# A two-layer decoder with routed experts, one core: merged loads on two queues, three row scatters ahead of an inverse root, the last ranks one tile later

## The chip, the core and the metric

The kernel runs on one core of a Trainium2 chip. A core has TensorE (PE; its weight loads are PEld), VectorE (DVE), ScalarE (ACT), GpSimd (POOL) and SyncE (SP), which issues transfers. The metric is the device time of one execution in microseconds (us), lower is better. The times are the median of runs; the profile is one execution, recorded by itself.

## What is computed

x is 2048 rows (32 sequences of 64) of 128 numbers. Cut to what matters:

```python
qk = jnp.einsum('bsd,btd->bst', x, k)                    # 512 keys, the same for all
x = _layernorm(x + softmax(qk * scale[:, None, :]) @ v)  # scale: 4 rows of x per sequence
qh, kh = _rope(x @ Wq), _rope(ctx @ Wk)                  # 16 heads of 8
score = jnp.where(mask == 0, -10000.0, qh @ kh.T / math.sqrt(8))
x = _layernorm(x + softmax(score) @ (ctx @ Wv) @ Wo + bo)
probs = softmax(x @ router_W + router_b)                 # 8 experts, only the best is used
h = relu(x @ W1[best] + b1[best])                        # 128 -> 512 -> 128
x = _layernorm(x + probs[best] * (h @ W2[best] + b2[best]))
```

## The kernel before

The rows are 16 tiles of 128 (NT = 16), two sequences each. The kernel has two parts.

**Attention.** `pipeline(slot)` (L342) runs 21 slots. In slot s, six stages work on six tiles: a on tile s (scores against the 512 keys, softmax, attention over v, first sum), p on tile s-1 (first layer norm, queries and keys with rope), q on s-2 (values and scores of the cross attention), r on s-3 (transposed scores, exponentials, attention), w on s-4 (output matrix, second sum, second layer norm, giving x2), c on s-5 (transpose of x2, router logits). Each engine has its own `slot` function, written out by hand, and runs its instructions in that order; semaphores tie the engines together. The names of PE's pieces: the keys' scores are L514, the transposes of the probabilities p L576, the attention over v L600, the query matmuls L583, the scores of stage q L436. POOL does each inverse root of a layer norm in two instructions (`root`, L1165 to L1169; `root2` is the one of stage w), and the sum behind the rope products (L1212). DVE does the rope products (L849). ScalarE makes `kbd` out of that sum (L729), and stage q's scores wait for it.

**Sorting.** Rows are sorted by expert into 23 pages of 128 rows (FT = 23) in a table in HBM named `pages`. This goes in three batches of tiles, 0 to 7, 8 to 12, 13 to 15 (`BATCHES`). For each, DVE picks the expert of each row (`choose`), PE counts ranks (`rank(b)`), DVE makes the row's place (`new_pages`, `rows_of`, ending in `place_i`, L1026), and POOL writes each tile's rows there by an indirect transfer (`scatter(t)`, L1223). The table is filled with blank rows beforehand by one transfer of SP (L401).

**Experts.** `expert_pipeline` (L347) then runs over the 23 pages: SP loads a page (L416, `xs`), PE transposes it (L613), ScalarE copies it and the weights of the page's expert (L742, L749), PE does the two layers (L622, L635), DVE and ScalarE the rest, POOL writes the result rows. The first six pages (EARLY) are known after two batches; their loads wait for the 13 scatters of these (L413).

**Loads.** All go over SP in order: keys, x of tile 0 (four transfers: `xt`, `xk`, two of `scale_bc`), the identity, v, the other constants, then slot by slot x of the next tile, and `ct` and mask of the tile. Slot 0 adds nine transfers of weights and biases, slots 2 to 5 two experts each (four transfers per expert), slot 7 the blank rows.

`keep_warm` (L425) issues a matmul on zeros whose result nobody reads. At the end of the attention part, x2 of tile 15 goes through the logits; then ScalarE does `exp_logits`, loads the table for the square root (L774) and starts on the experts.

## Time and profile before

| what | us |
|---|---|
| median of 3 runs | 231.33 (229.87 to 232.13) |
| the profiled execution, its own time | 231.74 |
| its span | 229.9 |
| PE busy | 199.4 (87% of the span) |
| DVE busy | 177.4 (77%) |
| ACT busy | 116.3 (51%) |
| POOL busy | 89.1 (39%) |
| mean granted clock of PE, share of full speed | 0.926 |

The span runs from the first to the last recorded instruction; some 1.8 us of the time lie around it. Busy PE time holds waiting inside the pipelined matmuls too, so it says less than the chain of waits does. Times in rows are from the span's start.

### The profile page before, as it was taken

Reading aid. Unit: us, or ns where it says so; the run is one execution under the profiler, and the core shown is the slowest. Engines: PE = TensorE matmul, PEld = TensorE weight load, DVE = VectorE, ACT = ScalarE, POOL = GpSimd, SP = SyncE. Lnnn points to the kernel's source line nnn. Section 1 sums busy time; section 2 is a strip of 40 time slices with the busy share of each in tenths; the row PEclk is TensorE's granted clock in tenths of the full one; section 3 lists DMA queues with packets and bytes.
Section 4 is the critical chain, followed back from the end, with each engine's and each line's share of the span. In section 5 each row is a group of like instructions: output and inputs, shape, how many; then the busy total and the mean of one; then the engine's idle time right before and its main releaser. Section 6 shows DMA issues by size and latency. Waiting matters only on the chain. (4 is left out here: it accounts for less than half of the span.)

```text
span 229.9 us, 6800 instructions
## 1 busy us (share of the span) xinstructions
PE 199.4 (87%) x2199; PEld 148.8 (65%) x2199; DVE 177.4 (77%) x579; ACT 116.3 (51%) x331; POOL 89.1 (39%) x161
## 2 busy tenths in 40 slices
PE   6498799999999899999999997985549999999930
PEld 2165585686686585685685683754217999999920
DVE  0146867888888878978999989689936999999960
ACT  2214544564654554554555552532016888888810
POOL 1024322432522522432422456551733245554551
PEclk9979999999999999999999997699555999999995
DMA  5833577787169512122112010010112133311100
GB/s 148 252 82 78 133 225 230 192 216 219 51 165 160 126 37 77 37 64 82 46 49 74 16 43 0 26 46 3 37 35 66 42 97 96 79 36 32 33 14 0
DMA packets 25809, 19.78 MB, mean 86 GB/s; under 512 B 6679, under 2 KB 20764, under 8 KB 25776
## 3 DMA queue, kind: packets, MB, share of 16 engines
q1 hardware_dynamic: 24528, 17.25, 29.5%
q0 software_dynamic: 1248, 2.12, 2.8%
q8 instruction: 18, 0.29, 0.6%
q14 instruction: 15, 0.12, 0.2%
HBM read 15.70 MB, written 4.10 MB: 86 GB/s over the span
## 5 line engine op out<-in xcount | busy, mean ns | idle before, releaser
L1167 POOL TENSOR_SCALAR ve<-mv 128x1 f32<-128x1 f32 x32 | 6.2, 193 | 76.0 <-DVE mv L842 46.4
L1230 POOL DMA_INDIRECT out<-res,xs x23 | 22.4, 972 | 22.9 <-DVE res L1152 21.4
L824 DVE TENSOR_REDUCE sc_max<-ps_sc 128x16 f32<-128x1024 f32 x16 | 19.6, 1222 | 12.7 <-PE ps_sc L436 12.7
L693 ACT ACTIVATE p_sb<-s_sb,s_nmax 128x512 f32<-128x512 f32 x16 | 11.5, 721 | 28.4 <-DVE s_nmax L801 28.4
L436 PE MATMUL ps_sc<-kbd,qkt 32*64 32x256 f32 x256 | 21.6, 406 | 4.8 <-ACT kbd L729 2.7
L729 ACT ACTIVATE kbd<-qkt,cst 128x128 f32<-128x128 f32 x64 | 20.4, 390 | 9.7 <-POOL qkt L1212 9.7
L635 PE MATMUL ps_sc<-w_sb,ht_sb 128*128 x184 | 24.6, 277 | 0.2 <-issue 0.2
L685 ACT ACTIVATE pbt<-ps_bt 128x512 f32<-128x512 f32 x32 | 17.5, 595 | 11.3 <-PE ps_bt L473 11.3
L635 PEld LDWEIGHTS ps_sc<-w_sb,ht_sb 128*128 128x128 f32 x184 | 22.6, 194 | 0.4 <-issue 0.4
L1223 POOL DMA_INDIRECT pages<-x,place_i x16 | 16.1, 1008 | 12.5 <-DVE place_i L1026 8.5
L514 PE MATMUL ps_s<-kt_sb,xt 128*128 128x512 f32 x32 | 18.4, 658 | 1.6 <-DMA scale_bc<-in_x_scale 1.6
L831 DVE TENSOR_TENSOR sd_sb<-ps_sc,sc_max 128x1024 f32<-128x1024 f32 x16 | 19.4, 1210 | 0.1
L600 PE MATMUL ps_pt<-v_sb,pt_sb 128*128 128x128 f32 x128 | 18.1, 287 | 1.1 <-ACT pt_sb L711 1.1
L1169 POOL TENSOR_TENSOR rstd<-ve,half_neg 128x1 f32<-128x1 f32 x32 | 18.0, 562 | 2.7
L473 PE MATMUL ps_bt<-cst,sd_sb 128*128 128x128 f32 x128 | 17.9, 285 | 0.0
L600 PEld LDWEIGHTS ps_pt<-v_sb,pt_sb 128*128 128x128 f32 x128 | 16.4, 200 | 1.8 <-ACT pt_sb L711 1.8
L749 ACT COPY near<-near_sb 128x644 f32 x23 | 16.8, 729 | 1.0 <-DVE xb L1123 0.9
L436 PEld LDWEIGHTS ps_sc<-kbd,qkt 32*64 32x64 f32 x256 | 7.1, 132 | 14.6 <-ACT kbd L729 11.0
L1212 POOL TENSOR_TENSOR qkt<-rope_cs 128x256 f32<-128x256 f32 x16 | 11.7, 732 | 11.8 <-DVE rope_cs L849 11.8
L711 ACT COPY pt_sb<-ps_pt 128x512 f32<-128x512 f32 x16 | 9.4, 587 | 13.1 <-PE ps_pt L576 13.1
L473 PEld LDWEIGHTS ps_bt<-cst,sd_sb 128*128 128x128 f32 x128 | 15.7, 155 | 0.0
L860 DVE TENSOR_SCALAR x<-r,mv,rstd 128x128 f32<-128x128 f32 x16 | 10.4, 649 | 6.7 <-POOL rstd L1169 6.7
(175 smaller groups left out, 474.7 us busy)
## 6 DMA issues: line engine op xcount, KB each, us to landing
scale_bc<-in_x_scale SPq DMA_DIRECT2D x32, 128.0 KB, 3.1
near_sb<-in_w SPq DMA_DIRECT2D x8, 256.0 KB, 3.5
w_sb<-in_w SPq DMA_DIRECT2D x8, 256.0 KB, 3.9
pages<-blank SPq DMA_DIRECT2D x1, 1495.0 KB, 11.5
xs<-pages SPq DMA_DIRECT2D x23, 65.0 KB, 1.9
xt<-in_x_t SPq DMA_DIRECT2D x16, 64.0 KB, 2.1
xk<-in_x_tok SPq DMA_DIRECT2D x16, 64.0 KB, 2.6
ct<-in_ctx_t SPq DMA_DIRECT2D x16, 64.0 KB, 1.9
```

What stands on the lines that cost most here:

```text
L436: mm = nc.tensor.matmul(ps_sc[n * S:(n + 1) * S, cols], qkt[q.place][rows, n * S:(n + 1) * S], kbd[q.place][rows, n].rearrange("p h k -> p ...
L473: mm = nc.tensor.transpose(ps_bt[:, h * P:(h + 1) * P], sd_sb[r.place][:, 2 * h:2 * h + 2, :].rearrange("p h k -> p (h k)"), ident)
L514: nc.tensor.matmul(ps_s[:, :], xt[a.place][:, :], kt_sb[:, :], start=True, stop=True).then_inc(s_ready, 1)
L600: mm = nc.tensor.matmul(ps_o, pt_sb[:, t * P:(t + 1) * P], v_sb[:, t, :], start=(t == 0), stop=(t == TB - 1))
L635: mm = nc.tensor.matmul(ps_y[y.place % 2], ht_sb[y.place % 2][:, f * P:(f + 1) * P], w2_sb[:, bass.ds(expert * (FB * D) + f * D, D)], star ...
L685: nc.scalar.activation(pbt[:, n * BANK:(n + 1) * BANK], ps_bt[:, n * BANK:(n + 1) * BANK], ACT.Exp).then_inc(bt_copied, 1)
L729: mm = nc.scalar.activation(kbd[p.place][:, :, h, :], qkt[p.place][:, P:2 * P].rearrange("p (n k) -> p n k", n=2), ACT.Copy, scale=cst[:, ...
L749: nc.scalar.copy(near[x.place % 2][:, :], near_sb[:, bass.ts(expert, NEAR)]).then_inc(near_copied, 1)
L824: nc.vector.tensor_reduce(sc_max[:, :], ps_sc[:, :].rearrange("p (h k) -> p h k", k=S), AX.X, ALU.max).then_inc(scmax_ready, 1)
L831: nc.vector.tensor_tensor(sd_sb[q.place][:, :, :], ps_sc[:, :].rearrange("p (h k) -> p h k", k=S), spread(sc_max[:, :], 2, [P, HEADS, S]), ...
L1169: nc.gpsimd.tensor_tensor(rstd[:, :], ve[:, :], half_neg[:, :], ALU.pow).then_inc(rstd_ready, 1)
L1230: pool.indirect_dma_start(out, bass.IndirectOffsetOnAxis(xs[done.index][:, D:D + 1].bitcast(U32), 0), res[done.place][:, :], None, bounds_ ...
```

## The change

Six things change.

1. Loads are merged: `xk` and `scale_bc` of a tile are one array of 640 columns with the scale already repeated for each row (`x_and_scale`), the seven weight matrices one (`w_sb`), the two biases one (`bias_bc`). Waits follow: PE's keys' scores wait for `xt` and the keys alone, the transposes of p for the identity alone, the attention over v for v alone.
2. At the start ScalarE's queue issues `x_and_scale` of tile 0 and the identity; SP issues keys, xt0 and v. The other constants now come after the weights, in slot 0.
3. Experts are loaded one in each of slots 2 to 9, and the blank rows by 23 transfers in slots 8 to 10.
4. In slots 0 and 1 the order changes: the keys' scores of tile 1 and DVE's work on them go into slot 0, the transposes of p(1) ahead of stage p; the memsets of `vz` go to DVE's start. One `keep_warm` less at the start, one more in slot 18, one less in slot 20.
5. On POOL, three of the five scatters of the second batch stand ahead of root2(14), two behind it.
6. On PE, `rank` of the last batch stands behind the transpose of the first page.

```diff
@@ sync
-                load(xt[a.place][:, :], x_t[:, bass.ts(a.index, P)], x_in[a.place])
-                load(xk[a.place][:, :], x_tok[bass.ts(a.index, P), :], x_in[a.place])
-                for n in range(2):
-                    load(scale_bc[a.place][n * S:(n + 1) * S, :],
-                         x_scale[bass.ds(a.index * 2 + n, 1), :].to_broadcast([S, T]), x_in[a.place])
+                load(xt[a.place][:, :], x_t[:, bass.ts(a.index, P)], xt_in[a.place])
+                load(xs_in_sb[a.place][:, :], x_and_scale[bass.ts(a.index, P), :], x_in[a.place])
...
-                if a and a.index == STAGES + 1:
-                    sp.wait_ge(blank_ready, 1)
-                    sp.dma_start(pages.rearrange("(j p) c -> p j c", p=P),
-                                 spread(blank[:, :], 1, [P, FT, ROW])).then_inc(blanked, 16)
+                    if a.index == 0:
+                        load(w_sb[:, :], weights, proj_in)
+                        load(bias_bc[:, :], biases.to_broadcast([P, D + E]), proj_in)
+                        load(cst[:, C_COS:], consts[:, C_COS:], consts_in)
+                    if 2 <= a.index < 2 + E:
+                        load_expert(a.index - 2)
+                    for j in range(FT):
+                        if a.index == STAGES + 2 + j // 8:
+                            sp.wait_ge(blank_ready, 1)
+                            sp.dma_start(pages[j * P:(j + 1) * P, :], blank[:, :]).then_inc(blanked, 16)
 
             load(kt_sb[:, :], attn_kt, keys_in)
-            load_first(Tile(0, 0))
-            load(ident, consts[:, C_ID:C_ID + P], consts_in)
-            load(v_sb[:, :, :], attn_v, consts_in)
-            load(cst[:, C_COS:], consts[:, C_COS:], consts_in)
+            load(xt[0][:, :], x_t[:, 0:P], xt_in[0])
+            load(v_sb[:, :, :], attn_v, values_in)
@@ scalar
+            act.dma_start(xs_in_sb[0][:, :], x_and_scale[0:P, :]).then_inc(x_in[0], 16)
+            act.dma_start(ident, consts[:, C_ID:C_ID + P]).then_inc(ident_in, 16)
             act.wait_ge(pool_setup, 2)
@@ tensor
+                if a and a.index != 1:
+                    keys_scores(a)
+                if a and a.index == 0:
+                    keep_warm(1, ps_bt[:, 0:BANK])
+                    keys_scores(Tile(0, 1))
+                if a and a.index == 1:
+                    keep_warm(1, ps_bt[:, 0:BANK])
...
-                if w and not r or c and not w:
+                if w and not q:
                     keep_warm(1, ps_bt[:, 0:BANK])
 
             def expert_slot(x, h, y, done):
+                if x and x.index == 1:
+                    rank(NB - 1)
...
             pe.wait_ge(idle_set, 1)
-            keep_warm(2, ps_bt[:, 0:BANK])
+            keep_warm(1, ps_bt[:, 0:BANK])
             pe.wait_ge(keys_in, 16)
             pipeline(slot)
 
-            rank(NB - 1)
@@ vector
+                if a.index == 0:
+                    scale_scores(Tile(0, 1))
+                    negate_max(Tile(0, 1))
...
             nc.vector.memset(idle_sb[:, :], 0.0).then_inc(idle_set, 1)
+            for n in range(2):
+                cp = nc.vector.memset(vz[n][:, :, :], 0.0)
+            cp.then_inc(setup_done, 1)
@@ gpsimd
                     if p:
                         rope_sum(p)
+                    if r and not q:
+                        for t in range(BATCHES[1][0], BATCHES[1][0] + 3):
+                            scatter(t)
                     if w:
                         root2(w)
                     if p:
                         for t in range(4, BATCHES[0][1]):
                             scatter(t)
-                if r and not q:
-                    for t in range(*BATCHES[1]):
-                        scatter(t)
+                    if r and not q:
+                        for t in range(BATCHES[1][0] + 3, BATCHES[1][1]):
+                            scatter(t)
...
                 if t == 0:
-                    pool.wait_ge(blanked, 16)
+                    pool.wait_ge(blanked, FT * 16)
```

PE's row at the start of the program, before:

```order
L428 MATMUL ps_bt<-idle_sb 128x512 x2
L514 MATMUL ps_s<-kt_sb,xt0 128x512
L428 MATMUL ps_bt<-idle_sb 128x512
L576 MATMUL ps_pt<-cst,p_sb 128x128 x4
L600 MATMUL ps_pt<-v_sb,pt_sb 128x128 x4
L514 MATMUL ps_s<-kt_sb,xt1 128x512
L428 MATMUL ps_bt<-idle_sb 128x512
L538 MATMUL ps_p<-ct0,w_qk 128x128 x2
L545 MATMUL ps_p<-cst,x1_0 128x128
L576 MATMUL ps_pt<-cst,p_sb 128x128 x4
L583 MATMUL ps_p<-x1t,w_qk 128x128 x2
L600 MATMUL ps_pt<-v_sb,pt_sb 128x128 x4
```

The same place in the changed kernel (its own line numbers: L424 is keep_warm, L512 the keys' scores, L506 the transposes of p, L608 the attention over v, L548 the keys of the cross attention, L557 the transpose of x1, L589 the query matmuls):

```order
L424 MATMUL ps_bt<-idle_sb 128x512
L512 MATMUL ps_s<-kt_sb,xt0 128x512
L424 MATMUL ps_bt<-idle_sb 128x512
L512 MATMUL ps_s<-kt_sb,xt1 128x512
L506 MATMUL ps_pt<-cst,p_sb 128x128 x4
L608 MATMUL ps_pt<-v_sb,pt_sb 128x128 x4
L424 MATMUL ps_bt<-idle_sb 128x512
L548 MATMUL ps_p<-ct0,w_sb 128x128 x2
L506 MATMUL ps_pt<-cst,p_sb 128x128 x4
L557 MATMUL ps_p<-cst,x1_0 128x128
L589 MATMUL ps_p<-x1t,w_sb 128x128 x2
L608 MATMUL ps_pt<-v_sb,pt_sb 128x128 x4
```

The scores of tile 1 moved ahead of the transposes of p(0), and the transposes of p(1) ahead of x1's.

POOL's row from the root of tile 13 on (L1167 and L1169 are one root, L1223 the scatters), before:

```order
L1167 TENSOR_SCALAR ve2<-mv2 128x1
L1169 TENSOR_TENSOR rstd2<-ve2,half_neg 128x1
L1167 TENSOR_SCALAR ve2<-mv2 128x1
L1169 TENSOR_TENSOR rstd2<-ve2,half_neg 128x1
L1223 DMA pages<-x2,place_i 2944x130 x5
L1167 TENSOR_SCALAR ve2<-mv2 128x1
L1169 TENSOR_TENSOR rstd2<-ve2,half_neg 128x1
L1223 DMA pages<-x2,place_i 2944x130 x3
```

The same in the changed kernel (L1189 and L1191 the root, L1248 the scatters):

```order
L1189 TENSOR_SCALAR ve2<-mv2 128x1
L1191 TENSOR_TENSOR rstd2<-ve2,half_neg 128x1
L1248 DMA pages<-x2,place_i 2944x130 x3
L1189 TENSOR_SCALAR ve2<-mv2 128x1
L1191 TENSOR_TENSOR rstd2<-ve2,half_neg 128x1
L1248 DMA pages<-x2,place_i 2944x130 x2
L1189 TENSOR_SCALAR ve2<-mv2 128x1
L1191 TENSOR_TENSOR rstd2<-ve2,half_neg 128x1
L1248 DMA pages<-x2,place_i 2944x130 x3
```

Three scatters moved ahead of the root of tile 14, and two stayed between it and the root of tile 15.

SP's row of slot 8 in the changed kernel; before, this slot had no expert and no blank rows:

```order
L365 DMA ct0<-in_ctx_t 128x128
L365 DMA mk0<-in_mask 128x64
L365 DMA near_sb<-in_w1 128x512
L365 DMA near_sb<-in_b1 128x4
L365 DMA near_sb<-in_b2 128x128
L365 DMA w2_sb<-in_w2 128x512
L400 DMA pages<-blank 128x130 x8
L365 DMA xt0<-in_x_t 128x128
L365 DMA x_and_scale0<-in_x_and_scale 128x640
```

The x loads that slot 9 issues, for tile 10, stand behind an expert's four loads and eight transfers of blank rows.

## Rows read from the trace of the kernel before

**Rows 1.** The page: granted clock of PE in 40 slices, tenths of full speed.

```profile
PEclk9979999999999999999999997699555999999995
```

**Rows 2.** The chain of waits, end of the span: start us, us, engine, tile, line.

```profile
168.46 0.20 POOL ve L1167
...
169.34 0.36 DVE x L860
...
174.57 1.22 PE ps_s L622 x4
...
179.69 0.45 PE ps_s L622 x4
```

**Rows 3.** The timeline of the start: start us, us, engine, line, operation [idle before].

```profile
1.45 3.54 PE L428 MATMUL ps_bt<-idle_sb 128*128 128x512 f32 x4 [1.45 <-DVE idle_sb L1156]
...
5.98 1.10 PE L514 MATMUL ps_s<-kt_sb,xt 128*128 128x512 f32 x2 [1.00 <-DMA scale_bc<-in_x_scale]
...
10.18 0.66 PE L576 MATMUL ps_pt<-cst,p_sb 128*128 128x128 f32 x4 [2.25 <-DMA cst<-in_consts]
...
11.51 2.07 PE L600 MATMUL ps_pt<-v_sb,pt_sb 128*128 128x128 f32 x8 [0.68 <-ACT pt_sb L711]
...
15.98 0.34 DVE L807 TENSOR_SCALAR x<-r,mv,rstd 128x128 f32<-128x128 f32 x1
...
16.43 1.50 DVE L813 MEMSET vz<- 128x768 f32 x2
...
18.18 0.68 DVE L849 TENSOR_TENSOR rope_cs<-ps_p,cst 128x512 f32<-128x512 f32 x1
```

**Rows 4.** Transfers of the start: size, us to landing; then two windows, GB/s last.

```profile
kt_sb<-in_attn_kt SPq DMA_DIRECT2D x1, 256.0 KB, 2.6
...
0.00:5.75 5.75, 3.54 (x4) 1.17 (x4) 0.48 (x1) 1.49 (x2) 0.67 (x10) 1.00 0.52 148
5.75:11.50 5.75, 2.61 (x8) 1.10 (x8) 1.02 (x4) 1.40 (x3) 0.00 (x0) 0.99 0.85 251
```

**Rows 5.** The timeline of slots 7 to 9, PE and SP, and the page's DMA issues.

```profile
65.19 0.43 SPq L401 DMA_DIRECT2D pages<-blank  x1
...
68.49 1.12 PE L514 MATMUL ps_s<-kt_sb,xt 128*128 128x512 f32 x2
...
68.84 2.09 SPq L360 DMA_DIRECT2D xt<-in_x_t  x1
...
77.74 1.13 PE L514 MATMUL ps_s<-kt_sb,xt 128*128 128x512 f32 x2 [0.63 <-DMA scale_bc<-in_x_scale]
...
pages<-blank SPq DMA_DIRECT2D x1, 1495.0 KB, 11.5
```

**Rows 6.** The timeline from 157 to 176 us: places, roots, scatters, first page loads.

```profile
157.15 0.20 DVE L1026 TENSOR_REDUCE place_i<-place_e 128x5 uint32<-128x40 f32 x1
...
161.16 0.19 POOL L1167 TENSOR_SCALAR ve<-mv 128x1 f32<-128x1 f32 x1 [4.74 <-DVE mv L842]
...
165.87 0.18 DVE L842 BATCH_NORM_AGGREGATE mv<-st 128x2 f32<-128x6 f32 x1
...
166.12 0.99 POOL L1223 DMA_INDIRECT pages<-x,place_i  x1 [0.30 <-issue]
...
166.81 0.31 DVE L1095 TENSOR_SCALAR page_row_i<-page_row 128x17 int32<-128x17 f32 x1
...
167.42 0.97 POOL L1223 DMA_INDIRECT pages<-x,place_i  x1 [0.30 <-issue]
...
170.87 6.26 SPq L416 DMA_DIRECT2D xs<-pages  x6
...
175.04 0.18 DVE L1026 TENSOR_REDUCE place_i<-place_e 128x3 uint32<-128x24 f32 x1
...
176.03 1.03 POOL L1223 DMA_INDIRECT pages<-x,place_i  x1 [6.72 <-DVE place_i L1026]
```

**Rows 7.** Instructions on the tile pages: duration in ns, least, median and greatest.

```profile
L1223 POOL DMA_INDIRECT pages<-x,place_i x16: 969/976/1205, 134.6 to 178.6; - x16
```

More of the change, by code:

```diff
@@ L502, in attend, with transpose_p, keys_scores @@
                 mm.then_inc(bo_ready, 1)
+            def transpose_p(a):
+                if a.index == 0:
+                    pe.wait_ge(ident_in, 16)
+                pe.wait_ge(p_ready, a.done)
+                wait_before(pe, r1_ready, a)
+                for t in range(TB):
+                    mm = nc.tensor.transpose(ps_pt[:, t * P:(t + 1) * P], p_sb[:, t * P:(t + 1) * P], ident)
+                mm.then_inc(pt_ready, 1)
+            def keys_scores(a):
+                pe.wait_ge(xt_in[a.place], a.landed)
+                wait_before(pe, s_scaled, a)
+                nc.tensor.matmul(ps_s[:, :], xt[a.place][:, :], kt_sb[:, :], start=True,
+                                 stop=True).then_inc(s_ready, 1)
             def slot(a, p, q, r, w, c):
@@ L542, in slot @@
                     score_rows(q, (1, 3)).then_inc(sc_ready, 1)
+                if a and a.index == 1:
+                    transpose_p(a)
                 if p:
@@ L568, in slot @@
                     pe.wait_ge(ao_ready, w.done)
[L569 to L577 removed]
+                    nc.tensor.matmul(ps_wo(w), ao[:, :], w_o, start=True, stop=True).then_inc(wo_ready, 1)
+                if a and a.index != 1:
+                    transpose_p(a)
                 if p:
@@ L656, in _, with copy_p @@
         def _(act):
+            def copy_p(a):
+                act.wait_ge(pt_ready, a.done)
+                wait_before(act, o_ready, a)
+                nc.scalar.copy(pt_sb[:, :], ps_pt[:, :]).then_inc(pt_copied, 1)
             def copy_rank(b):
```

111 lines of the change are left out of this document (46 added, 65 removed).

## Prediction

> **What bounds the kernel now.** I read the page's clock line first, then the chain of waits, then the timeline at three places. The clock line [rows 1] reads 9 over most of the span, 7 in the slice from 11.5 us, 7 and 6 from 138 to 149, and 5 from 161 to 178. So TensorE, which is busy nearly everywhere, runs three stretches wholly or partly at its lower level of 1.2 GHz. The reader is to see that the chain has three different parts. The start, until the first scores at about 21 us, is a serial chain with little beside it [rows 3]. Then 13 slots of about 8.6 us each are bound by VectorE and TensorE together; loads only matter there if they come late, which happens once [rows 5]. The turn from attention to experts, 157 to 175 us, is a serial chain over GpSimd, VectorE, TensorE and ScalarE [rows 2, 6]. The experts then are TensorE alone. The change works on the start, on that one late load, and on the turn.
>
> **The start.** Three things in order. First, keys_scores(0) begins at 5.98 [rows 3], when the last of six loads of SP has landed. Now it needs only the keys and xt0, the first two of SP; x_and_scale0 comes over ScalarE's queue. The keys alone took 2.6 us from their issue at 0.73 [rows 4], and xt0 follows 0.47 later, so undisturbed it could begin at 3.5. But keys (256 KB), xt0 (64) and x_and_scale0 (320) now move together, 640 KB. The core moved 148 GB/s times 5.75 us, 851 KB, in its first 5.75 us, which is 170 GB/s from the issue at 0.73, and 251 GB/s in the next 5.75 [rows 4]. At 170, 640 KB are in at 4.5; at 251 the 3.5 of the keys holds. I take 4.15, nearer to the slow end, as the start of a transfer counts fully here. That matmul pair will be cold, since only one keep_warm (two passes of 0.88 us, by the 3.54 us for four [rows 3]) stands ahead of it, with a gap behind. Cold it takes 1.77 us instead of 1.10, so it ends at 5.9 against 7.08: 1.2 us earlier, and so are scores, maximum and exponential.
>
> The Trainium skill, in "DMA: Bandwidth & Descriptors", section "Issuing engines are not separate DMA queues", says that a second issuing engine saves only issue time, since all transfers share the same 16 DMA engines. That speaks for 4.15 and against 3.5, a difference of 0.65 us in this term; no row of this trace shows two issuing queues at the start.
>
> Second, the transposes of p(0) start at 10.18, having waited 2.25 us for constants [rows 3]. The identity now comes by itself, early. What is late next is TensorE's own row: keep_warm and keys_scores(1) now stand ahead of transpose_p(0), 5.9 + 1.77 + 1.77 = 9.4 if all cold, 8.5 if the higher level returns on the way. The exponential wasn't last before, and it too comes 1.2 earlier. From the transposes to the attention over v it is 1.33 us, and that takes 2.07 cold, as before [rows 3], or about half of it warm. It ends at 10.9 (8.5 + 1.33 + 1.05) to 12.8 (9.4 + 1.33 + 2.07), against 13.58. I take 11.7, near the middle: gain 1.9, bounds 0.8 and 2.7.
>
> Third, from there x1(0) came 2.40 us later, at 15.98 [rows 3]. VectorE did the scores of tile 1 in between; those are now done before, and I take 2.1. Then two memsets of vz (1.50 us together, 16.43 to 17.93) and the small ones stood ahead of the rope products, which started at 18.18, 2.20 behind x1(0). The memsets go to a time when VectorE is idle, and transpose_p(1) no longer stands ahead of the query matmuls. The trace has no row for this order: the 2.20 can stay (if the query matmuls were as late as the memsets) or lose 1.50. I take 1.8, nearer to the 2.20, as x1's transpose, its copy and the query matmuls remain a chain. So the rope products start at 11.7 + 2.1 + 1.8 = 15.6, against 18.18. **Gain of the start 2.6 us, bounds 0.8 and 4.0.** The scores of tile 0 hang on them through qkt and kbd. The merged weights and the constants (the start loads 2.4 MB all told) are in by about 12, since 2.3 MB had moved by 11.5 before [rows 4], ahead of their users at 12 to 14.
>
> **The late load.** One transfer of blank pages, 1495 KB, is issued at 65.19 and takes 11.5 us [rows 5]. Behind it xt for tile 9 needs 2.09 us to be issued alone, and its matmul at 77.74 waits 0.63 for the load. Now there are 23 transfers of 65 KB in slots 8 to 10, 8 of them behind each slot's expert load. At 0.43 to 0.47 us each their issue spreads over 3.7 us and moves some 140 GB/s, about the 130 that the one transfer reached, so little piles up. A slot is 8.62 us (68.49 to 77.74, less the wait), and 65.19 lies 5.3 into its slot. In slots 8 and 9 the expert's four loads go out from +5.3 to +7.2 and the blanks to +10.9, so the next x loads leave 2.3 us into the next slot, where 6.3 us are left; before the blanks such a load had to land in 8.3. **Gain 0.6 us, bounds 0.6 and a loss of 5 (a rival below).** Merged loads in the other slots and experts spread over eight slots gain nothing, as nobody waits for a load there.
>
> **The turn.** In before, place_i of batch 1 ends at 157.35 [rows 6], GpSimd is idle until root2(14) at 161.16 and then issues five scatters, the last two at 166.12 and 167.42, 1.30 apart, so the first near 162.2. root2(15) stands behind them: it starts at 168.46 [rows 2], though its input was there at 166.05 [rows 6], and x2(15) starts at 169.34. Now three scatters go into the idle time. A first scatter starts 0.81 us behind its place_i (176.03 against 175.22 [rows 6]), so 158.2; the third ends at 158.2 + 1.30 + 1.30 + 0.97 = 161.8. root2(14) starts at 161.85, 0.7 later than before, and x2(14) is 0.6 late. VectorE's row behind it has no slack up to the page rows, which ended at 167.12 [rows 6] and now end at 167.7. The last two scatters run 162.9 to 165.2. root2(15) has its input at 166.65 and is done at 167.6. So x2(15) starts at 167.75: gain 1.6 us. The whole 2.2 us that it waited is the upper bound, when x2(14) is not late.
>
> What is late next? The loads xs<-pages began at 170.87, 3.45 behind the start of the last scatter (167.42) [rows 6]; now at 164.2 + 3.45 = 167.7, and the first lands some 1.9 later. So the first xs transposes, which now run ahead of rank(2), hide beside x2(15) and the logits. ScalarE's chain (exp_logits, table load, near) follows x2(15) as before, and the first expert matmul moves from 174.57 [rows 2] to 173.0. The rank moves behind one transpose that waits for nothing, and costs nothing; if xs0 landed only at 171, rank and GpSimd's last scatters would slip with it. **Gain 1.6 us, bounds 0.9 and 2.2.**
>
> **The clock behind the turn.** The first expert matmuls are cold, 1.22 us for four, and warm 0.45 [rows 2]; the clock line rises just after 178 [rows 1], some 4.1 us after 174.57. The keep_warm right ahead of the logits' end, which made TensorE busy from 171, is gone; the one added in slot 18 stands ahead of six nearly idle us and won't hold the clock. The other cold stretches lasted about 3.4 us (a 7 in one slice of 5.75) and some 7 us (7 and 6, near 141) [rows 1]. I take 5.1 us instead of 4.1, at half speed: **loss 0.5 us, bounds a gain of 0.4 and a loss of 1.4** (3.4 and 7 us).
>
> **Sum.** -2.6 - 0.6 - 1.6 + 0.5 = -4.3 us. The profiled execution took 231.74 (span 229.9), so 227.4; the median of the runs shown is 231.33, 0.4 lower, so on its scale 227.0, 1.9% faster. A measurement of this kernel tells about 1% from no change.
>
> **Rivals.**
> (a) The start stays cold. With a single keep_warm TensorE idles ahead of the keys and stays at the lower level until past L600(0); its attention ends at 12.8 and the start gains 1.5 instead of 2.6, and the clock behind the turn takes its upper loss of 1.4: 227.0 + 1.1 + 0.9 = 229.0. For it: fewer idle matmuls at both places. Against it: between 5.9 and 9.4 the row has no hole.
> (b) Scatters and VectorE get in each other's way. The page row op of 166.81 took 0.31 us and ended at 167.12, with the scatter that began at 166.12 and ended at 167.11 [rows 6]; scatters range from 0.97 to 1.21 us [rows 7]. If each of the three early ones takes 0.24 more, root2(14) and all behind it slip 0.7: 227.7. The Trainium skill, "SBUF — State Buffer", section "Who interferes with whom", has it that GpSimd and VectorE in a 2-port mode take a shared port pair in turn, the second blocked until the first ends. By that rule, the trace agrees at 166.81; in 158 to 162 VectorE has one small op of that kind, so the cost there is small.
> (c) Slower: the blank pages starve the x loads. If the x loads behind 8 blanks land as late after their issue as xt at 68.84 did (7.5 us, to 76.3), they come 2.3 + 0.5 + 7.5 = 10.3 us into a slot of 8.6, and each of two slots waits the 1.7 and, as loads behind them slip too, up to 2.2; with the 0.6 not gained that is +5.0: 232.0, slower than before. It decides from 6.2 us of landing on. Against it: the pile of 1.5 MB that made the 7.5 is never there.
> (d) The stretch near 141, cold for some 7 us, falls elsewhere or not at all. It starts when TensorE sat idle for a moment and costs at most 3.4 us; the runs of before differ by 2.3. That gives 224.8, with a luckier start.
>
> **Chances.** Forecast 0.55 (225.6 to 228.4), (a) 0.14, (b) 0.10, (c) 0.04, (d) 0.17. The range for 8 in 10 runs from 224.6 to 229.2. Faster by over 1% (below 229.0): the forecast, (b), (d) and half of (a), 0.88; within 1% 0.09; slower by over 1% 0.03.
>
> **What would show it.** Right: keys_scores(0) near 4.2, transposes of p(0) near 9, rope products near 15.6, no wait for a load after 20 us, root2(14) near its input plus 0.8 and root2(15) no longer behind a scatter, x2(15) 1.6 us earlier after the shift of the start, the first expert matmul likewise. Wrong: a first matmul at 5 or later, the rope products still behind 17, keys_scores of tiles 10 and 11 waiting for loads, the late xs pages (from the seventh on) now holding TensorE, or a cold stretch of over 6 us in the experts.

## The result and the profile of the changed kernel

The changed kernel takes **227.33 us** (median of 4 runs, 227.02 to 227.53), the kernel before, beside it on the same chip, 231.73 us (229.87 to 233.06). The ratio is 0.986, with a 95% interval from 0.982 to 0.991. The profiled execution took 227.02 us, its span is 225.2 us, against 229.9 before.

The prediction was 227.0 us, so the sum came out. Its parts did not all come out: the start gave half of what was forecast, and a shorter stretch at the lower clock, which was a rival and no part of the sum, made up for it by luck.

The page's clock line of the changed kernel, to be read against [rows 1]:

```profile
PEclk9999999999999999999999999799755999999985
```

The 7 in the slice from 11.5 us is gone, and near 141 one slice below 9 is left of two. The stretch at 5 behind the turn is there as before.

The start in the timeline (start us, us, engine, line, operation, idle before). L512 is the keys' scores, L506 the transposes of p, L608 the attention over the values:

```profile
5.25 2.04 PE L512 MATMUL ps_s<-kt_sb,xt 128*128 128x512 f32 x2 [1.74 <-DMA xt<-in_x_t]
7.09 1.91 PE L424 MATMUL ps_bt<-idle_sb 128*128 128x512 f32 x2
...
8.80 1.74 PE L512 MATMUL ps_s<-kt_sb,xt 128*128 128x512 f32 x2
...
10.38 0.60 PE L506 MATMUL ps_pt<-cst,p_sb 128*128 128x128 f32 x4
...
14.96 0.36 DVE L824 TENSOR_SCALAR x<-r,mv,rstd 128x128 f32<-128x128 f32 x1 [1.07 <-POOL rstd L1191]
...
16.88 0.69 DVE L860 TENSOR_TENSOR rope_cs<-ps_p,cst 128x512 f32<-128x512 f32 x1 [1.21 <-PE ps_p L589]
```

The first scores start 0.73 earlier than in [rows 3] (5.98) and not 1.8, since TensorE waited 1.74 us for the loads. They take 2.04 instead of 1.10, so they end 0.2 later than before. The transposes of p(0) wait for no constants any more, but start at 10.38 (before 10.18), because two slow pairs stand ahead of them. x1(0) is 1.02 earlier, the rope products 1.30.

The turn, POOL and VectorE, answering to [rows 2, 6]:

```profile
154.00 0.20 DVE L1042 TENSOR_REDUCE place_i<-place_e 128x5 uint32<-128x40 f32 x1
...
157.62 0.97 POOL L1248 DMA_INDIRECT pages<-x,place_i  x1 [0.30 <-issue]
...
158.66 0.19 POOL L1189 TENSOR_SCALAR ve<-mv 128x1 f32<-128x1 f32 x1
...
159.53 0.34 DVE L871 TENSOR_SCALAR x<-r,mv,rstd 128x128 f32<-128x128 f32 x1 [0.50 <-POOL rstd L1191]
...
161.09 0.97 POOL L1248 DMA_INDIRECT pages<-x,place_i  x1 [0.30 <-issue]
...
163.51 0.19 POOL L1189 TENSOR_SCALAR ve<-mv 128x1 f32<-128x1 f32 x1 [1.46 <-DVE mv L853]
...
164.38 0.35 DVE L871 TENSOR_SCALAR x<-r,mv,rstd 128x128 f32<-128x128 f32 x1
...
169.45 1.23 PE L632 MATMUL ps_s<-xst,near 128*128 128x128 f32 x4 [1.12 <-ACT near L763]
```

L1248 is a scatter, L1189 the first half of a root, L871 x2 and L632 the first expert matmul. The third scatter ends 0.07 ahead of root2(14), which no longer finds GpSimd idle: x2(14) waits 0.50 for it. The root of tile 15 now waits for VectorE (1.46), no longer behind a scatter. From place_i to x2(15) it is 10.4 us, against 12.2 before.

The stretch at the lower clock near 141, in windows of 2 us (columns: PE, PEld, DVE, ACT, POOL busy with counts, granted clock, DMA share, GB/s). Before:

```profile
138.00:140.00 2.00, 0.66 (x8) 0.11 (x2) 1.84 (x6) 1.25 (x4) 0.82 (x3) 1.00 0.00 0
140.00:142.00 2.00, 1.92 (x20) 1.03 (x20) 1.93 (x8) 0.03 (x1) 1.60 (x4) 0.79 0.00 0
142.00:144.00 2.00, 2.00 (x19) 1.08 (x12) 1.90 (x7) 0.60 (x3) 1.66 (x2) 0.50 0.10 33
144.00:146.00 2.00, 2.00 (x11) 2.00 (x12) 0.72 (x2) 0.35 (x2) 0.41 (x1) 0.50 0.10 33
146.00:148.00 2.00, 2.00 (x31) 1.62 (x29) 1.93 (x7) 1.17 (x3) 1.48 (x3) 0.51 0.00 0
```

And in the changed kernel:

```profile
136.00:138.00 2.00, 0.66 (x8) 0.11 (x2) 1.86 (x6) 1.27 (x4) 0.82 (x3) 1.00 0.00 0
138.00:140.00 2.00, 1.94 (x21) 1.05 (x22) 1.93 (x8) 0.01 (x1) 1.59 (x4) 0.99 0.00 0
140.00:142.00 2.00, 2.00 (x14) 1.55 (x15) 1.90 (x7) 0.95 (x4) 1.67 (x2) 0.50 0.10 33
142.00:144.00 2.00, 2.00 (x14) 1.91 (x13) 1.28 (x4) 0.25 (x1) 0.82 (x2) 0.66 0.10 33
144.00:146.00 2.00, 1.66 (x52) 0.95 (x50) 1.97 (x6) 1.99 (x6) 1.64 (x4) 1.00 0.04 8
```

In both, TensorE is idle for 1.3 of 2 us (busy 0.66) when no new tile comes in, and a stretch at 1.2 GHz follows. It is some 6.8 us long before and 3.4 after (the time below 1.00, summed over windows of 0.5 us).

So that runs can be compared, I cut each profile at the same five instructions; a difference of starts in two rows of the timeline is one cell (the differences are taken before rounding). "A" is the start of x1(0), "B" from there to the last keys' scores, "C" from there to the last query scores, "D" from there to x2(15), "E" from there to the first expert matmul, "F" from there to the end of the span:

| kernel | A | B | C | D | E | F | span |
|---|---|---|---|---|---|---|---|
| before | 15.98 | 113.52 | 19.92 | 19.92 | 5.23 | 55.3 | 229.9 |
| changed | 14.96 | 112.55 | 18.77 | 18.10 | 5.07 | 55.8 | 225.2 |
| difference | -1.02 | -0.97 | -1.15 | -1.82 | -0.16 | +0.5 | -4.6 |

### The profile page after: what moved, and what is told of

Same layout as the page of the kernel before. It is cut to its first block and busy times, and to the rows that moved or that the text cites. A ratio compares the mean times of both kernels' runs of the same rounds, so it can differ in the third digit from the quotient of the medians.

```text
span 225.2 us, 6795 instructions
## 1 busy us (share of the span) xinstructions
PE 196.1 (87%) x2197; PEld 146.9 (65%) x2197; DVE 177.4 (79%) x579; ACT 115.8 (51%) x331; POOL 89.0 (40%) x161
## 5 line engine op out<-in xcount | busy, mean ns | idle before, releaser
L1189 POOL TENSOR_SCALAR ve<-mv 128x1 f32<-128x1 f32 x32 | 6.1, 191 | 70.8 <-DVE mv L853 42.3
L432 PE MATMUL ps_sc<-kbd,qkt 32*64 32x256 f32 x256 | 21.1, 398 | 5.2 <-ACT kbd L743 3.2
L707 ACT ACTIVATE p_sb<-s_sb,s_nmax 128x512 f32<-128x512 f32 x16 | 11.5, 720 | 22.4 <-DVE s_nmax L818 22.4
L1248 POOL DMA_INDIRECT pages<-x,place_i x16 | 16.2, 1013 | 13.6 <-DVE place_i L1042 10.0
L512 PE MATMUL ps_s<-kt_sb,xt 128*128 128x512 f32 x32 | 19.3, 689 | 1.7 <-DMA xt<-in_x_t 1.7
L1191 POOL TENSOR_TENSOR rstd<-ve,half_neg 128x1 f32<-128x1 f32 x32 | 17.9, 560 | 2.7
L608 PE MATMUL ps_pt<-v_sb,pt_sb 128*128 128x128 f32 x128 | 17.1, 276 | 1.0 <-ACT pt_sb L669 1.0
L469 PE MATMUL ps_bt<-cst,sd_sb 128*128 128x128 f32 x128 | 17.3, 279 | 0.0
L608 PEld LDWEIGHTS ps_pt<-v_sb,pt_sb 128*128 128x128 f32 x128 | 15.5, 192 | 1.4 <-issue 1.0
L811 DVE CUSTOM_DVE_ANT_0 s_sb<-ps_s,x_and_scale 128x512 f32<-128x512 f32 x16 | 10.4, 648 | 6.7 <-PE ps_s L512 6.6
L469 PEld LDWEIGHTS ps_bt<-cst,sd_sb 128*128 128x128 f32 x128 | 15.2, 152 | 0.0
```

What stands on the lines that cost most here:

```text
L432: mm = nc.tensor.matmul(ps_sc[n * S:(n + 1) * S, cols], qkt[q.place][rows, n * S:(n + 1) * S], kbd[q.place][rows, n].rearrange("p h k -> p ...
L469: mm = nc.tensor.transpose(ps_bt[:, h * P:(h + 1) * P], sd_sb[r.place][:, 2 * h:2 * h + 2, :].rearrange("p h k -> p (h k)"), ident)
L512: nc.tensor.matmul(ps_s[:, :], xt[a.place][:, :], kt_sb[:, :], start=True, stop=True).then_inc(s_ready, 1)
L608: mm = nc.tensor.matmul(ps_o, pt_sb[:, t * P:(t + 1) * P], v_sb[:, t, :], start=(t == 0), stop=(t == TB - 1))
L1191: nc.gpsimd.tensor_tensor(rstd[:, :], ve[:, :], half_neg[:, :], ALU.pow).then_inc(rstd_ready, 1)
L1248: pool.indirect_dma_start(pages, bass.IndirectOffsetOnAxis(place_i[:, t:t + 1], 0), x2[:, t, :], None, bounds_check=FT * P - 1, oob_is_err ...
```

## The experiments

The kernels were timed in groups, each group on one chip together with the kernel before. A ratio is to the kernel before of the same group; differences in us between kernels of different groups are less sure than that.

### The scatters: taken out, alone, and one fewer

undo_scatters leaves all five scatters behind root2(14) in the changed kernel; its edit is shown. scatters_alone is the other way round, the kernel before with the reordering only (these lines the other way, at their place in the old code):

```diff
-                    if r and not q:
-                        for t in range(BATCHES[1][0], BATCHES[1][0] + 3):
-                            scatter(t)
                     if w:
                         root2(w)
...
-                        for t in range(BATCHES[1][0] + 3, BATCHES[1][1]):
+                        for t in range(*BATCHES[1]):
```

> The changed kernel with all five scatters of the second batch behind root2(14) again. Theory: the change's gain at the turn is this edit. From the end of place_i of batch 1 to the start of x2(15) it was 11.99 us in the kernel before and is 10.18 in the changed one; here it is 12.0 again (11.8 to 12.2), x2(15) waits about 2.2 us for its root, and the time is 1.8 us above the changed kernel's (1.4 to 2.2, clock apart). Rival: the gain comes from the rank's new place or the merged loads; then the stretch stays below 11.

> The kernel before with nothing but the three scatters ahead of the second-last inverse root. Theory: from the last query scores to x2(15) it takes 18.1 us and not 19.9 (the changed kernel: 18.10; the changed kernel without the scatters: 19.86; before: 19.92), the first expert matmul comes 1.8 earlier, less 0.2 to 0.4 that the stretch at the lower clock behind it takes back: 1.4 to 1.8 below the kernel before in the same job. Rival 'the loads on two queues and the rank are needed for it': under 1.0.

undo_scatters: 228.74 us (228.54 to 228.94), ratio to the kernel before 0.990 (0.981 to 0.999), 1.4 above the changed kernel, which was timed in another group. Its stage D is 19.86, as before the change (19.92). The last scatter and the root behind it again:

```profile
164.25 0.97 POOL L1245 DMA_INDIRECT pages<-x,place_i  x1 [0.30 <-issue]
165.28 0.19 POOL L1189 TENSOR_SCALAR ve<-mv 128x1 f32<-128x1 f32 x1
165.55 0.57 POOL L1191 TENSOR_TENSOR rstd<-ve,half_neg 128x1 f32<-128x1 f32 x1
166.16 0.35 DVE L871 TENSOR_SCALAR x<-r,mv,rstd 128x128 f32<-128x128 f32 x1 [1.98 <-POOL rstd L1191]
```

scatters_alone: 228.30 us (226.34 to 229.38) beside 230.09 for the kernel before, ratio 0.988 (0.982 to 0.995). Stage D is 18.14, the changed kernel's. Both directions give **1.8 us** in the stage and 1.4 and 1.8 in the medians. The 1.4 alone would not settle it, as the intervals of the two ratios overlap; the stage does. The reordering needs neither the loads nor the rank.

scatters_alone has a second lesson. Its start is the old code, word for word, but x1(0) comes at 14.69 and not at 15.98:

```profile
5.93 2.05 PE L514 MATMUL ps_s<-kt_sb,xt 128*128 128x512 f32 x2 [0.70 <-DMA scale_bc<-in_x_scale]
7.77 1.91 PE L428 MATMUL ps_bt<-idle_sb 128*128 128x512 f32 x2
...
9.90 0.88 PE L576 MATMUL ps_pt<-cst,p_sb 128*128 128x128 f32 x4 [0.21 <-ACT p_sb L693]
11.45 0.71 PE L600 MATMUL ps_pt<-v_sb,pt_sb 128*128 128x128 f32 x4 [0.67 <-ACT pt_sb L711]
...
14.69 0.36 DVE L807 TENSOR_SCALAR x<-r,mv,rstd 128x128 f32<-128x128 f32 x1 [0.22 <-POOL rstd L1169]
```

The first scores ran slow here and fast in [rows 3], and the clock did not fall at 11.4. The old start thus has at least two forms 1.3 us apart, and the better one is as early as the changed kernel's (14.96). The 1.02 us of "A" in the comparison of the two profiles can't be put down to the loads.

two_ahead puts two scatters ahead of root2(14) and three behind:

```diff
-                        for t in range(BATCHES[1][0], BATCHES[1][0] + 3):
+                        for t in range(BATCHES[1][0], BATCHES[1][0] + 2):
...
-                        for t in range(BATCHES[1][0] + 3, BATCHES[1][1]):
+                        for t in range(BATCHES[1][0] + 2, BATCHES[1][1]):
```

> The changed kernel with two scatters ahead of root2(14) and three behind, instead of three and two. Theory: the third scatter ahead makes root2(14) late (158.66 against its input at 157.92) and x2(14) waits 0.50 us for it, and VectorE has no slack behind; with two ahead that wait goes, root2(15) still finds GpSimd free, and x2(15) starts 0.4 to 0.6 us earlier against the end of place_i (9.6 to 9.8 us after it instead of 10.18). The first page loads start 0.6 us later, which nobody waits for; the time falls 0.3 to 0.6 us. Rival, the pages: the loads wait for the last scatter, so the first expert matmul doesn't move or comes later, and the time stays or rises up to 0.5 us.

227.88 us (227.53 to 228.12), ratio 0.986 (0.978 to 0.995): no gain, where 0.3 to 0.6 were expected. Stage D is 17.89, 0.21 shorter, since root2(14) is back at VectorE's pace (it waits 0.70 for it); the start in this execution was 0.40 later (A 15.36). So the third scatter costs 0.2 us in the stage, less than can be told in the time.

### The rank

rank_back puts the last batch's rank ahead of the first page's transpose again:

```diff
-                if x and x.index == 1:
-                    rank(NB - 1)
...
             pipeline(slot)
+            rank(NB - 1)
```

> The changed kernel with the rank of the last batch ahead of the first page's transpose again. Theory 'the rank moves past a transpose that waits for nothing': the first expert matmul stays at 5.07 behind x2(15) within 0.15, since ScalarE's weights copy (near) ended last there, with an idle TensorE of 1.12 us; time 227.0 to 227.7. Rival 'the order sets the end of the turn' (the first page's transpose now waits for the rank, which waits for VectorE's choice at 167.6): the first expert matmul 0.3 to 0.6 later, 227.7 to 228.2.

227.50 us (227.35 to 228.10), ratio 0.987 (0.982 to 0.992). Stage E is 5.06, against 5.07: nothing, as the first theory says. The rank is hidden behind ScalarE's copy of the weights, `near`, wherever it stands. This run shared a chip with scatters_alone (228.30), from which it differs by the loads, the blank rows, the start and the `keep_warm` calls of slots 18 and 20: all of those are worth 0.8 us together by the medians, and the intervals of the two ratios (0.982 to 0.992 and 0.982 to 0.995) overlap, so even that is not clear of noise.

### The blank pages in one transfer

blank_once fills the table by one transfer, as before, but keeps the expert's four loads in that slot and the next:

```diff
-                    for j in range(FT):
-                        if a.index == STAGES + 2 + j // 8:
-                            sp.wait_ge(blank_ready, 1)
-                            sp.dma_start(pages[j * P:(j + 1) * P, :], blank[:, :]).then_inc(blanked, 16)
+                    if a.index == STAGES + 1:
+                        sp.wait_ge(blank_ready, 1)
+                        sp.dma_start(pages.rearrange("(j p) c -> p j c", p=P),
+                                     spread(blank[:, :], 1, [P, FT, ROW])).then_inc(blanked, 16)
...
-                    pool.wait_ge(blanked, FT * 16)
+                    pool.wait_ge(blanked, 16)
```

> The changed kernel with the blank rows in one transfer in slot 7 again, as in the kernel before; experts stay at one per slot. Theory: one pile of 1.5 MB makes the x load of tile 9 late, and the wait of its keys' scores returns: slot 8 (from the keys' scores of tile 8 to those of tile 9) takes 9.1 to 9.4 us instead of 8.54, the time is 0.6 to 0.9 us up. It may be more, up to 2 us, since an expert's load now stands in the same slots. Rival, the merged x loads or the spreading of the experts removed the wait, not the blanks: then slot 8 stays at 8.5 to 8.6 and the time is unchanged.

235.48 us (234.94 to 236.69), ratio 1.018 (1.009 to 1.028): **8.1 us above the changed kernel**, four times the most that I had expected. The issue, then the wait:

```profile
65.72 0.41 SPq L399 DMA_DIRECT2D pages<-blank  x1
...
67.12 4.79 SPq L365 DMA_DIRECT2D xt<-in_x_t  x1
...
79.04 2.07 PE L512 MATMUL ps_s<-kt_sb,xt 128*128 128x512 f32 x2 [3.66 <-DMA xt<-in_x_t]
```

SP needed 4.79 us to issue one 64 KB load behind the 1.5 MB, and TensorE sat 3.66 us. What follows costs more than the wait:

```profile
76.00:80.00 4.00, 0.96 (x1) 0.50 (x2) 0.97 (x2) 0.35 (x2) 0.74 (x2) 0.74 0.96 244
80.00:84.00 4.00, 3.85 (x16) 1.46 (x14) 1.22 (x5) 0.81 (x2) 0.90 (x2) 0.50 0.35 124
84.00:88.00 4.00, 4.00 (x26) 2.57 (x26) 1.72 (x3) 0.43 (x2) 0.00 (x0) 0.50 0.03 7
88.00:92.00 4.00, 4.00 (x23) 4.00 (x22) 2.76 (x7) 1.97 (x5) 1.45 (x3) 0.56 0.68 166
```

The clock falls in the wait and stays at 0.5 for 13.7 us. The slot with the wait takes 12.27 us instead of 8.54 (keys' scores 66.77 to 79.04), the next one 14.21: 3.7 us of waiting became 9.4. So what the spreading guards against is the mechanism of rival (c), and it is real; in the changed kernel it doesn't occur. Merging the x loads and moving expert loads into these slots without the spreading would have been slower than the kernel before.

### The start: one queue, other loads, more warm matmuls

Four kernels, each the changed kernel but for a few lines. one_queue takes the two loads off ScalarE's queue and issues them on SP behind the keys and xt0:

```diff
             load(xt[0][:, :], x_t[:, 0:P], xt_in[0])
+            load(xs_in_sb[0][:, :], x_and_scale[0:P, :], x_in[0])
+            load(ident, consts[:, C_ID:C_ID + P], ident_in)
             load(v_sb[:, :, :], attn_v, values_in)
...
-            act.dma_start(xs_in_sb[0][:, :], x_and_scale[0:P, :]).then_inc(x_in[0], 16)
-            act.dma_start(ident, consts[:, C_ID:C_ID + P]).then_inc(ident_in, 16)
```

> The changed kernel, but SP issues x_and_scale of tile 0 and the identity behind keys and xt0, ahead of v; ScalarE's queue issues nothing. Theory, sharing: the keys landed 3.9 us after their issue in the changed kernel and 2.6 in the kernel before because 384 KB of ScalarE's queue move beside them. Then here the keys land 2.6 to 2.9 us after issue, the first scores start at 3.6 to 3.9 us instead of 5.25, the rope products at 15.6 to 16.4 instead of 16.88, and the time falls 0.5 to 1.3 us below the changed kernel's. Rival, the merged loads themselves: rows of 2560 bytes are slow to start; then the keys' landing stays above 3.5 us and the first scores at 4.9 or later. Second rival, issue time: what ScalarE's queue saved is lost, the scale lands later than the scores need it, and the rope products start at 17.2 or later.

keys_first keeps two queues, but ScalarE's carries xt0 and the identity (64 KB each), SP's the keys, then x_and_scale0:

```diff
-            act.dma_start(xs_in_sb[0][:, :], x_and_scale[0:P, :]).then_inc(x_in[0], 16)
+            act.dma_start(xt[0][:, :], x_t[:, 0:P]).then_inc(xt_in[0], 16)
...
-            load(xt[0][:, :], x_t[:, 0:P], xt_in[0])
+            load(xs_in_sb[0][:, :], x_and_scale[0:P, :], x_in[0])
```

> The changed kernel, but the first tile's inputs change sides: ScalarE's queue carries the first transposed tile and the identity (64 KB each), SyncE's the keys, then x and scale, then the values. Theory 'share' (the keys land late because 320 KB of x and scale are moved beside them by the same 16 DMA engines): beside the keys there are now only 128 KB, so the keys land 2.8 to 3.2 us after their issue (2.7 with one queue, 3.6 to 4.0 with the changed kernel's two), the first scores start near 4.0 to 4.3, x1(0) near 13, and the kernel takes 224.8 to 226. Rival 'second queue' (any transfer on a second queue holds the first one up, whatever its size): keys land 3.6 us or more after issue, first scores at 4.9 or later, 227 to 227.6. Rival 'values' (what is late is the transfer behind): keys early, but x and scale late, the scaling on VectorE starting at 7 or later: no gain.

start_warm2 has two pairs of idle matmuls at the start, as the kernel before:

```diff
             pe.wait_ge(idle_set, 1)
-            keep_warm(1, ps_bt[:, 0:BANK])
+            keep_warm(2, ps_bt[:, 0:BANK])
```

> The changed kernel with two pairs of idle matmuls at the start, not one, so that TensorE is busy until near 5.5 us as in the kernel before. Theory 'cold start': the first scores start 0 to 0.5 later than in the changed kernel (5.0 to 5.9) but take 1.1 us, not 2.04, so they end near 6.8 against 7.29, and the attention start gains 0.3 to 0.5: 226.8 to 227.1. Rival 'the transposes stand behind the filler' (the gain is taken back since the softmax's transposes wait for the filler matmuls and for the second scores anyway): x1(0) the same within 0.2, time 227.2 to 227.6. Rival: another fall of the clock between 7 and 15 us, x1(0) later by 1, 228.3.

one_queue_xt1 is one_queue with the second tile's xt loaded ahead of the identity, and not again in slot 0:

```diff
+            load(xt[1][:, :], x_t[:, P:2 * P], xt_in[1])
             load(ident, consts[:, C_ID:C_ID + P], ident_in)
```

> The one-queue kernel with the second transposed tile (64 KB) loaded behind x and scale, ahead of the identity and the values. In the one-queue kernel the second keys' scores waited for that tile and ran 7.15 to 8.28, and the transposes of p(0) behind them started 8.11, 0.4 to 0.6 behind the softmax. Theory: second scores near 6.0, transposes of p(0) near 7.6, x1(0) 0.4 to 0.6 earlier than 12.69, time 223.9 to 224.3 (one-queue kernel 224.54). Rival (the identity and the values are now late by as much as the tile came ahead): transposes of p(0) at 8.1 or later or the attention over the values at 9.5 or later, no gain or 0.3 lost.

"Keys land" is the time from the issue of the keys' load to its landing, "idle ahead" how long TensorE sat idle before the first scores; with A they are of one profiled execution each.

| kernel | us, median (all) | ratio to before | keys land | first scores | idle ahead of them | A |
|---|---|---|---|---|---|---|
| changed | 227.33 (227.02 to 227.53) | 0.986 | 3.9 | 5.25 | 1.74 | 14.96 |
| keys_first | 226.74 (226.67 to 227.61) | 0.985 (0.978 to 0.991) | 3.4 | 4.48 | 0.96 | 14.46 |
| one_queue | 224.54 (223.81 to 225.91) | 0.974 (0.964 to 0.984) | 2.7 | 3.74 | 0.22 | 12.69 |
| one_queue_xt1 | 226.56 (225.74 to 226.70) | 0.981 (0.975 to 0.988) | 2.6 | 3.66 | none shown | 12.29 |
| start_warm2 | 225.26 (224.44 to 226.21) | 0.978 (0.970 to 0.985) | 3.7 | 5.05 | none shown | 12.67 |

one_queue gained 2.8 us, far over what was expected of it (0.5 to 1.3). Its profile is 3.4 us shorter than the changed kernel's; 2.3 of these lie in A, and 0.8 in C, where this execution had no stretch at the lower clock. The clock columns can't tell what the start did, as they read 1.00 all through it; the durations do:

```profile
3.74 1.99 PE L514 MATMUL ps_s<-kt_sb,xt 128*128 128x512 f32 x2 [0.22 <-DMA xt<-in_x_t]
...
5.57 1.02 PE L426 MATMUL ps_bt<-idle_sb 128*128 128x512 f32 x2
...
7.15 1.13 PE L514 MATMUL ps_s<-kt_sb,xt 128*128 128x512 f32 x2 [0.56 <-DMA xt<-in_x_t]
```

start_warm2 arrives at the same x1(0) although its keys land at 4.4, a microsecond later:

```profile
5.05 1.10 PE L512 MATMUL ps_s<-kt_sb,xt 128*128 128x512 f32 x2
5.98 1.02 PE L424 MATMUL ps_bt<-idle_sb 128*128 128x512 f32 x2
7.03 1.10 PE L512 MATMUL ps_s<-kt_sb,xt 128*128 128x512 f32 x2
```

And keys_first, 0.8 earlier than the changed kernel with its first scores, stays slow for all three pairs (2.05 at 4.48, 1.92 at 6.32, 1.91 at 8.03); its x1(0) at 14.46 is no better than that of other executions of the changed start. Early keys alone aren't the gain. **What counts is when TensorE reaches full speed, and with no idle gap ahead of the first scores it got there earlier.** That moment is in the trace: its record of the granted clock begins with it, at 10.24 us in the changed kernel, 5.55 in one_queue and 4.92 in start_warm2, and the columns read 1.00 where the record has nothing. In the five profiles with a gap under 0.5 us (both_warm and one_queue_warm_gap below are two of them) it lies from 4.9 to 7.5 us and x1(0) from 12.3 to 13.5; in the seven with 1 to 2 us of gap (keys_first, and six kernels that share the changed kernel's start) from 8.4 to 11.1, and x1(0) from 13.9 to 15.4. The gap doesn't settle it alone. The kernel before idled 1.00 us ahead of its first scores and ran them fast, as full speed had come at 4.61, before the gap; the same code with a gap of 0.70 got there at 10.44 (scatters_alone).

start_warm2 is the cleanest of these: its edit is one pair of idle matmuls, 226.8 to 227.1 were expected, and all four of its times (224.44 to 226.21) lie below all four of the changed kernel's, though in another group. Its expectation had priced the first pair alone, and the pairs behind it ran fast too.

Of what was expected of the keys, 'share' fits best (they land after 2.6 to 2.9 us in the three one-queue kernels, 3.4 with 128 KB and 3.6 to 4.2 with 384 KB beside them on a second queue; 3.4 lies between the 3.2 I gave 'share' and the 3.6 of 'second queue'), but its time for keys_first, 224.8 to 226, was wrong.

one_queue_xt1 did what it was to do (A 0.4 earlier), and took 2.0 us more, in another group (the ratio is 0.981 against 0.974, and the intervals overlap). Its profile has two cold stretches that one_queue's lacks, 3.4 us from 27 and 6.8 us from 146; with them B is 114.20 (+1.67) and D 19.64 (+1.5). Whether the edit or the execution brought them isn't shown.

### The stretch near 141

warm_gap adds a pair of idle matmuls to the changed kernel in the two slots without a new tile, where TensorE was idle for 1.3 us:

```diff
+                if p and not a:
+                    keep_warm(1, ps_bt[:, 0:BANK])
                 if q:
```

> The changed kernel with one pair of idle matmuls more in the two slots in which no new tile comes in, ahead of the query matmuls of that slot (where TensorE is idle for a good microsecond near 137 us), so that TensorE is less idle there. Theory 'idle time drops the clock': the stretch at a granted clock of 0.5 near 140 (3.4 us long in the changed kernel, 6.8 in the kernel before, absent with one queue) is gone; the last query scores start 1.0 to 1.7 us earlier than 146.28, less 0.1 to 0.3 for the added matmuls; time 226.0 to 226.9. Rival 'where it falls is a matter of the moment' (the one-queue kernel has the same idle gap and no cold stretch): the cold stretch stays or moves, time 227 to 228.5.

both_warm is warm_gap with start_warm2's second pair; one_queue_warm_gap is warm_gap with one_queue's loads.

> The changed kernel with both additions of idle matmuls: two pairs at the start (that alone: 225.26) and one pair in each of the two slots without a new tile (that alone: 226.63, no cold stretch near 140). Theory 'the gains add' (the start's 2.0 stays; the cold stretch of 3.4 us near 138 that the two-pair kernel still had, worth 0.8 by the span from the last keys' scores to the last query scores, goes): first scores near 5.05 and 1.1 us long, last query scores 17.96 behind the last keys' scores, 224.3 to 224.8. Rival 'chance' (where the clock falls isn't set by these matmuls, and some execution without them lacks the stretch too): the stretch near 140 is there again, 225 to 226, and single times spread over 2 us as those of the two-pair kernel did.

> The one-queue kernel (224.54) with the pair of idle matmuls in the two slots without a new tile. The one-queue kernel had no cold stretch near 140 in its profile, so in that execution nothing is to be gained. Theory 'the added pair only removes the stretch': 224.2 to 224.7, keys land 2.7 us after issue as before, first scores near 3.7 to 3.9, x1(0) near 12.7, and the times of single executions lie closer together than 223.81 to 225.91. Rival 'chance': as before, or one of the cold stretches of the one-queue kernel with the second tile ahead (near 27 and near 146): 225 to 226.6. Against 'both_warm' it tells whether one queue gives more than a start that is kept warm: 'share' says equal within 0.3, since the start is then bound by the softmax.

| kernel | us, median (all) | ratio to before | A | B | C | D |
|---|---|---|---|---|---|---|
| warm_gap | 226.63 (225.92 to 227.09) | 0.984 (0.977 to 0.990) | 14.55 | 112.53 | 17.96 | 18.13 |
| both_warm | 225.81 (224.83 to 227.96) | 0.979 (0.973 to 0.984) | 13.50 | 114.17 | 17.97 | 19.69 |
| one_queue_warm_gap | 224.00 (223.21 to 225.80) | 0.973 (0.967 to 0.979) | 12.62 | 112.54 | 17.96 | 18.13 |

With the pair in the gap the stretch is gone near 140 in all three, and C is 17.96. But one_queue had no stretch there either, with the very gap:

```profile
133.70:135.70 2.00, 0.68 (x10) 0.11 (x2) 1.83 (x6) 1.24 (x4) 0.82 (x3) 1.00 0.00 0
135.70:137.70 2.00, 1.91 (x21) 1.02 (x22) 1.93 (x8) 0.03 (x1) 1.61 (x4) 1.00 0.00 0
```

And start_warm2, whose last keys' scores start at the same 125.22 us, did have it:

```profile
133.70:135.70 2.00, 0.67 (x10) 0.11 (x2) 1.83 (x6) 1.24 (x4) 0.82 (x3) 1.00 0.00 0
135.70:137.70 2.00, 1.91 (x21) 1.03 (x22) 1.93 (x8) 0.03 (x1) 1.61 (x4) 1.00 0.00 0
137.70:139.70 2.00, 2.00 (x15) 1.72 (x16) 1.90 (x7) 0.95 (x4) 1.65 (x2) 0.58 0.10 33
```

So an idle gap makes a fall possible and does not settle it. both_warm bears the rival 'chance' out in its time, though not in where the clock fell: the stretch near 140 is gone, but one lies from 147.5 to 154 and another from 28 to 31, and its first scores ran slow (1.96) although nothing was idle ahead of them. That profile is the slowest of its six executions. Its median is no better than start_warm2's. The sizes are steady, though: without a stretch C is 17.96 (six profiles), with 3.4 us at the lower clock 18.73 to 18.77 (four), with 6.8 us 19.88 to 19.92 (four). **3.4 us at half speed cost 0.8, 6.8 us cost 1.9.**

one_queue_warm_gap is the best kernel measured, 6.1 us below the kernel before in the same group. Against one_queue (0.974, another group) the difference is within the intervals, and its single times lie no closer together (223.21 to 225.80) than one_queue's, against what was expected.

## Why the prediction was right in its sum, step by step

- **The start: forecast -2.6, found -1.3 at the rope products. This step failed.** It put the first scores at 4.15, from 640 KB at a rate between those of [rows 4], with the keys taking their share. They came at 5.25: the keys landed 3.9 us after issue, at 4.67, and xt0 behind them at 5.12. It allowed for cold pairs but put them at 1.77 each, and the first two took 2.04 and 1.91; so it took 8.5 to 9.4 for what stands ahead of the transposes of p(0), and they started at 10.38. The working had named the gap ahead of the keys, and not priced it: with the gap filled the same kernel has x1(0) 2.3 us earlier. And it took the 15.98 of [rows 3] as the old start, where scatters_alone shows 14.69 from the same code; against that the loads and the new order gained next to nothing (rope products at 16.93 there, 16.88 here). Five loads, not six, stood ahead of the first scores in [rows 3]; nothing hangs on it.
- The sentence on the Trainium skill's rule ("DMA: Bandwidth & Descriptors", section "Issuing engines are not separate DMA queues") pointed the right way, and the runs go further than it: beside saving little, the second queue delayed what was needed first. In the window from 2 to 3 us the changed kernel moved 73 GB/s, one_queue 303; by 5 us the changed kernel had moved more in all (901 against 763 KB), but x, scale and identity, which nobody needed yet, were among it, and the keys landed at 4.67 against 3.44.
- **The late load: -0.6, found -0.7** (slot 8 took 9.25 and takes 8.54). TensorE waits for no load of x behind it. Rival (c) is out, for the reason given: the x loads behind eight blanks were on their way for 3.6 and 4.9 us, under the 6.2 from which on it decides. blank_once shows what it would have been.
- **The turn: -1.6, found -1.8 to x2(15) and -2.0 to the first expert matmul.** The three scatters cost root2(14) no more than forecast, and x2(15) left POOL's queue as said. Rival (b) is out: it needed 0.24 more for each of the three early scatters, and they took 1.04, 0.97 and 0.97. Its example was read rightly, as the page row op that took 0.31 beside a scatter took 0.20 in the changed kernel, at 164.18, with none beside it.
- **The clock behind the turn: +0.5, found +0.5 in F.** The rise came 4.6 us behind the first expert matmul, 4.1 before.
- **The stretch near 141: 0 in the forecast, -1.15 found.** Rival (d), with a third of its price of 3.4 (whose own time, 224.8, is not 227.0 less 3.4). It offset the start's miss, and that was luck. As the runs show, it belongs to the execution, not to the change, and a repeat may lack it: rank_back, the changed kernel with its rank back, had the long form (C 19.90) in a profile of the same total time.
- Rival (a), the start stays cold, did take place up to 10 us, but not in the attention over the values, which ran warm from 11.75 on (L608, 1.13 us for the eight, against 2.07 before).

What stays open: how much of the changed kernel's gain is its own start. The medians of one group give 0.8 us, not clear of noise, for loads, late load and start together, and the late load alone accounts for 0.5 to 0.7 of it (in scatters_alone, slot 8 takes 9.08). Which executions get which stretch of the clock I can't tell from these profiles.

## What to carry to other kernels

Cut two profiles at the same few instructions and compare stage by stage before believing a total: here a missed term of 1.3 us and a shorter cold stretch worth 1.15 nearly cancelled. An engine that waits for its first load should be given something to do until the load lands; that one pair of idle matmuls was worth more (2.1 us by the medians of two groups) than the rearranged loads. Row transfers on a queue that also carries a root on the critical path belong into the idle time ahead of it, and a large fill belongs into small pieces between the loads that someone waits for.

## What the runs showed of the hardware

- At the start the granted clock of the profile reads 1.00 while pairs of 128x512 matmuls take 2.04 us, against 1.02 to 1.10 later. The trace's record of the clock begins only at 10.24 us in the changed kernel. Durations, not the clock line, tell the state ahead of it. The same code gave 1.10 and 2.05 for the first scores in two executions (before, scatters_alone). The Trainium skill, "TensorE: Matmul & The Clock Gate", section "Part 1: The HAM clock gate (the "warmup" mystery)", says that the number of slow matmuls at a kernel's start differs from run to run; these two agree.
- A second queue at the start goes with a slower third microsecond: from 2 to 3 us the DMA engines read 0.64 busy at 73 GB/s in the changed kernel, 0.87 at 303 GB/s in one_queue; the rate then goes to 414 and 375 GB/s in the two microseconds behind, above one_queue's 167 and 289. The 73 is the lowest of nine profiles with two queues (73 to 220), and the five with one have 253 to 303. Why it is slow isn't shown. Windows of 1 us, the changed kernel:

```profile
2.00:3.00 1.00, 1.00 (x2) 0.00 (x0) 0.89 (x5) 0.99 (x2) 0.00 (x0) 1.00 0.64 73
3.00:4.00 1.00, 0.52 (x1) 0.00 (x0) 0.06 (x4) 0.16 (x1) 0.00 (x0) 1.00 1.05 414
```

and one_queue:

```profile
2.00:3.00 1.00, 1.00 (x2) 0.00 (x0) 0.89 (x5) 0.21 (x2) 0.00 (x0) 1.00 0.87 303
3.00:4.00 1.00, 0.78 (x2) 0.29 (x2) 0.06 (x4) 0.00 (x0) 0.00 (x0) 1.00 0.67 167
```

- Behind a 1.5 MB fill on the same queue, the issue of a 64 KB load took 4.79 us (blank_once), 2.09 in the kernel before, and up to 1.33 with the fill in pieces.
